# Holding unweighed expert blocks while the routing is computed, and new places for key and quantisation work

### What is the reference?

```
x += attention0(ln(x), ctx) @ Wc + bc      # stage A0
x += moe8(ln(x))                           # F0: softmax router, top 2 of 8 experts of 176, plus shared
x += attention1(ln(x), ctx)                # A1
x += moe32(ln(x))                          # F1: sigmoid router, 4 of 8 groups, top 8 of 32 experts of 128, plus shared
x += attention2(ln(x) @ Wq, ctx @ Wkv) @ Wout   # A2, causal, has keys of its own
x += ternary_ffn(ln(x))                    # F2: weights quantised in groups of 64, then rms norm
x += attention3(ln(x), ctx)                # A3
x += moe8(ln(x))                           # F3: sigmoid router, top 2 of 8, plus shared

# moe*: sum over experts e of w[token, e] * (silu(x @ gate_e) * (x @ up_e)) @ down_e
```

### Which lines change?

The product of silu and up goes unweighed into a ring of six SBUF slots (AV), and the weighing is an operation of its own afterwards, into bank B6; the down products of all routed stages gather in B5. Tables say at which step of the stage a block's weights are spread (BETWEEN the gate and the up matmuls, or AFTER them) and at which step its down product is made (DOWNS): blocks 2 to 4 are held, then two blocks a step are taken until the lag is two again. The steps, from the function below:

```diff
-H_START, H_EVERY, W_START = 12, 3, 32
-TQ_F0, TQ_A1, TQ_F1 = 2, 5, 1
+H_START, H_EVERY, W_START = 11, 3, 32
+TQ_F0, TQ_A1, TQ_F1 = 1, 5, 3
...
-TURN_AT = 3
+TURN_AT = 4
+HELD = 6
...
+def blocks_of_step(n):
+    between, after, downs = [], [], []
+    spread, down = 2, 2
+    for i in range(n + LAG):
+        between.append([])
+        after.append([])
+        downs.append([i - 2] if i in (2, 3) else [])
+        if i > TURN_AT:
+            ready = spread
+            if spread < min(i, n):
+                between[i], after[i] = [spread], [spread + 1]
+            elif spread < n:
+                between[i] = [spread]
+            spread += len(between[i] + after[i])
+            while down < min(ready, i - LAG + 1) and len(downs[i]) < 2:
+                downs[i].append(down)
+                down += 1
+    return between, after, downs
...
-KEYS1_AT = 3
-KEYS2_AT = 4
-KEYS2_UNITS = range(KEYS2_AT + 4, KEYS2_AT + 4 + 3 * UNITS, 3)
+KEYS1_AT = 8
+KEYS2_AT = 1
+KEYS2_UNITS = range(9, 9 + 3 * UNITS, 3)
...
-QUANT_AT = {F0: (range(KEYS1_AT, KEYS1_AT + 2 * TQ_F0, 2), 0),
-            F1: (range(KEYS2_UNITS[-1] + 3, KEYS2_UNITS[-1] + 3 + 4 * TQ_F1, 4), TQ_F0 + TQ_A1)}
+QUANT_AT = {F0: (range(KEYS1_AT - 1, KEYS1_AT - 1 + 2 * TQ_F0, 2), 0),
+            F1: (range(KEYS2_UNITS[-1] + 2, KEYS2_UNITS[-1] + 2 + 3 * TQ_F1, 3), TQ_F0 + TQ_A1)}
...
             def experts(f, to_stats=None):
+                def mul(i):
+                    n = f.step + i
+                    dve.wait_ge(S.sil, n + 1)
+                    dve.wait_ge(S.gu, n + 1)
+                    if f is F2:
+                        ge(dve, S.al, n - 1)
+                    dst = AV[:, n % HELD] if routed(f) else hidden(f, i)
+                    nc.vector.tensor_tensor(dst, B[2 + n % 2][:, 0:T], SIL[:, n % 3], ALU.mult).then_inc(S.mul, 1)
+
                 def weigh(i):
 
                     n = f.step + i
-                    dve.wait_ge(S.sil, n + 1)
+                    dve.wait_ge(S.mul, n + 1)
                     dve.wait_ge(S.wb, routed_at(f, i) + 1)
-                    nc.vector.tensor_tensor(SIL[:, n % 3], B[4][:, 0:T], SIL[:, n % 3], ALU.mult).then_inc(S.sw, 1)
...
+                    dve.wait_ge(S.al, n - 1)
+                    nc.vector.tensor_tensor(hidden(f, i), B[4][:, 0:T], AV[:, n % HELD], ALU.mult).then_inc(S.sw, 1)
...
                     for bank, side, signal in ((B[n % 2], 0, S.gate), (B[2 + n % 2], 1, S.gu)):
-                        if side == 1 and routed(f) and i > TURN_AT:
-                            weights_to_hidden(i if i > TURN_AT + 1 else TURN_AT)
-                        if side == 1:
+                        if side == 1 and routed(f):
+                            for b in step_table(BETWEEN, f, i):
+                                weights_to_hidden(b)
+                            ge(pe, S.mul, n - 1)
+                        elif side == 1:
                             ge(pe, S.al, n - 1)
```

More of the change, by code:

```diff
@@ L115 @@
 LOW_BY_DVE = range(4, 6)
-H_START, H_EVERY, W_START = 12, 3, 32
-TQ_F0, TQ_A1, TQ_F1 = 2, 5, 1
+H_START, H_EVERY, W_START = 11, 3, 32
+TQ_F0, TQ_A1, TQ_F1 = 1, 5, 3
 BEFORE_A2 = TQ_F0 + TQ_A1 + TQ_F1
-ORDER = {"A0": with_others(with_others(order(2), [("H", i, 0) for i in range(4)] + [("L", 0, 0)] + [("H", i, 0) for i in LOW_BY_DVE],
+ORDER = {"A0": with_others(with_others(order(2), [("H", i, 0) for i in range(4)] + [("L", 0, 0)] + [("H", i, 0) for i in range(LOW_BY_DVE[0], 8)],
                                        H_START, H_EVERY), [("W", i, 0) for i in LOW_BY_DVE], W_START, 2),
@@ L154, with step_table @@
 GRAIN = 16
-TURN_AT = 3
+TURN_AT = 4
+HELD = 6
 FIRST_SPLIT = 6
 EARLY = RING - AHEAD
+def blocks_of_step(n):
[16 more added lines that the diff above has]
+    return between, after, downs
+BETWEEN, AFTER, DOWNS = zip(blocks_of_step(NB8), blocks_of_step(NB32))
+def step_table(table, f, i):
+    return table[f is F1][i] if 0 <= i < f.n + LAG else []
 LIN_N = {"gate0": 8, "wc": 256, "router1": 32, "wq": 256, "wkv": 512, "wout": 256, "gate3": 8}
@@ L236, in build @@
         R8 = [sb(f"R8_{i}", [P, NT, 8]) for i in range(6)]
+        PAIRS = sb("PAIRS", [P, 2, NT, 16])
         R1 = sb("R1", [P, NT])
@@ L267, in build @@
         WT = sb("WT", [P, T], F32R)
-        sb("UNUSED", [P, 10 * BANK - 12 * T])
+        AV = sb("AV", [P, HELD, T])
+        sb("UNUSED", [P, 10 * BANK - 12 * T - HELD * T])
         with ExitStack() as lw_stack:
@@ L293, in out_at @@
         def out_at(name):
-            return mm_at(name)
+            return sum(NT for p in PRODUCTS[:PRODUCTS.index(name)] if p not in FFN)
         def routed_at(f, i):
@@ L303, in down_bank, with hidden @@
         def down_bank(f, t):
-            return B[5][:, bass.ts(t, D)] if f is F1 else B[6 + t][:, 0:D]
-        def hidden(n):
-            return B[2 + n % 2][:, T:2 * T]
+            return B[5][:, bass.ts(t, D)] if routed(f) else B[6 + t][:, 0:D]
+        def hidden(f, i):
+            n = f.step + i
+            if not routed(f):
+                return B[2 + n % 2][:, T:2 * T]
+            return AV[:, n % HELD] if i < 2 else B[6][:, bass.ts(n % 2, T)]
         def low_done(idx):
@@ L365, in _ @@
                 weights(idx)
-                if idx == FIRST_SPLIT - 1:
+                if idx == RING - 1:
                     sp.wait_ge(S.lwl, 1)
@@ L509, in experts @@
                 for i in range(f.n):
-                    ahead = f.w + i + AHEAD
-                    if FIRST_SPLIT <= ahead < NW and not (f is not F0 and i < EARLY):
-                        split_low(ahead)
+                    for b in step_table(DOWNS, f, i - 1):
+                        if f.w + b + RING < NW:
+                            split_low(f.w + b + RING)
                     if f is F1:
@@ L522, in _ @@
             values("A0")
+            whose_hidden()
             for idx in range(FIRST_SPLIT):
@@ L531, in _ @@
                 nc.gpsimd.tensor_tensor(X[:, t], X[:, t], BC[:], ALU.add).then_inc(S.wcb, 1)
-            zero_keys("A1")
-            values("A1")
+            for idx in range(FIRST_SPLIT, RING):
+                split_low(idx)
             group_ones()
@@ L537, in _ @@
                 root(1, t)
-            whose_hidden()
+            zero_keys("A1")
+            values("A1")
             experts(F0)
@@ L705, in hidden_high @@
                     n = f.step + i
-                    act.wait_ge(S.mul, n + 1)
+                    if routed(f) and i >= 2:
+                        act.wait_ge(S.sw, routed_at(f, i) + 1)
+                    else:
+                        act.wait_ge(S.mul, n + 1)
                     if f is F2:
                         ge(act, S.ss, i - 1)
-                        nc.scalar.activation(SQ[:, i % 2], hidden(n), ACT.Square).then_inc(S.sq, 1)
+                        nc.scalar.activation(SQ[:, i % 2], hidden(f, i), ACT.Square).then_inc(S.sq, 1)
                     ge(act, S.dn, n - 2)
-                    nc.scalar.copy(AH[:, n % 3], hidden(n)).then_inc(S.ah, 1)
+                    nc.scalar.copy(AH[:, n % 3], hidden(f, i)).then_inc(S.ah, 1)
                 def token_weights():
@@ L718, in experts @@
                     silu(i)
-                    if routed(f) and i == 2:
+                    if not routed(f):
+                        hidden_high(i)
+                        continue
+                    for b in step_table(AFTER, f, i - 1):
+                        hidden_high(b)
+                    if i in (1, 2):
+                        hidden_high(i - 1)
+                    for b in step_table(DOWNS, f, i - 1):
+                        if f.w + b + RING < NW:
+                            split_high(f.w + b + RING)
+                    if i == TURN_AT:
                         token_weights()
-                    if routed(f) and FIRST_SPLIT <= f.w + i + AHEAD < NW and not (f is not F0 and i < EARLY):
-                        split_high(f.w + i + AHEAD)
-                    hidden_high(i)
+                    for b in step_table(BETWEEN, f, i):
+                        hidden_high(b)
                     if f is F0 and i == KEYS1_AT:
-                        keys("A1", B[5])
+                        keys("A1", B[7])
                     for stage, c in quant_stages(f, i):
@@ L848, in mark, with of_taken @@
                 link(last)
-                link(nc.vector.tensor_scalar(chosen, rest, REPLACED, None, ALU.is_equal))
+            def of_taken(out, rest, v):
+                link(nc.vector.scalar_tensor_tensor(out=out, in0=rest, scalar=REPLACED, in1=v, op0=ALU.is_equal, op1=ALU.mult))
             def share(v, n):
@@ L864, in route_of_8 @@
                 soft = f is F0
[L865 to L871, removed]
+                if part == 0 and soft:
+                    dve.wait_ge(S.ln_mm, mm_at("F0") + 1)
+                    of_all = B[5][:, 0:NT * 8].rearrange("p (t n) -> p t n", t=NT)
+                    link(nc.vector.tensor_reduce(R1[:], of_all, AX, ALU.max))
```

(116 more changed lines are left out.)

33 lines of the change are left out of this document (13 added, 20 removed).

### What did one profiled run look like?

How to read it: one execution, slowest core, us unless ns; L and a number is a source line. 1 busy time by engine, 2 the same in 40 slices (tenths; PEclk the granted TensorE clock), 3 DMA queues, 4 the chain that set the end, 5 groups by cost and what they waited for, 6 DMA issues and landing times.

```text
span 371.5 us, 6642 instructions; the slowest of 8 cores (366.6 to 371.5 us)
## 1 busy us (share of the span) xinstructions
PE 316.4 (85%) x2297; PEld 265.2 (71%) x2297; DVE 227.5 (61%) x558; ACT 206.3 (56%) x422; POOL 173.4 (47%) x168
## 2 busy tenths in 40 slices
PE   7867868869757869599999989978789999979996
PEld 5636857769534438489999989856568965558996
DVE  4657444786879844754454775668755477545654
ACT  3791437547259853156677756379734428733741
POOL 4297453467944630056999748704625030000830
PEclk9985976999868987969999989999969999999999
DMA  7527021644002230024455645501004000000200
GB/s 177 162 86 207 23 81 56 189 126 136 22 8 66 65 133 0 1 86 126 137 169 169 176 147 172 170 2 57 2 1 129 0 3 0 2 3 0 86 0 31
DMA packets 12114, 29.80 MB, mean 80 GB/s; under 512 B 1840, under 2 KB 2480, under 8 KB 11952
## 3 DMA queue, kind: packets, MB, share of 16 engines
q1 hardware_dynamic: 12080, 29.37, 26.5%
HBM read 29.10 MB, written 0.26 MB: 79 GB/s over the span
## 4 chain that ended last, share of the span: by engine, by line
PE 58%; DVE 22%; ACT 10%; issue 7%; DMA 1%; POOL 1%; DVEq 0%; SPq 0%; ACTq 0%
PE B L1316 13%; PE B L1318 6%; PE B L1127 5%; PE B L1120 5%; PE B L1121 4%; PE B L1122 4%; PE B L1209 3%; PE B L1196 2%; DVE QK L964 2%; PE B L1233 2%; PE B L1218 2%; PE B L1337 2%; DVE QX L987 2%; DVE XN L782 2%; DVE QK L962 2%
## 5 line engine op out<-in xcount | busy, mean ns | idle before, releaser
L463 POOL TENSOR_TENSOR WL<-WS,WH 128x768 fp32r<-128x768 f32 x60 | 110.0, 1845 | 82.4 <-ACT WH L578 82.3
L1316 PE MATMUL B<-XT,WH 128*128 128x256 f32 x496 | 111.5, 295 | 3.8 <-DVE AL L1046 3.0
L1316 PEld LDWEIGHTS B<-XT,WH 128*128 128x128 f32 x496 | 88.4, 198 | 5.7 <-DVE AL L1046 4.2
L1318 PE MATMUL B<-XT,WL 128*128 128x256 f32 x248 | 66.7, 290 | 0.0
L578 ACT CAST WH<-WS 128x768 fp32r<-128x768 f32 x62 | 51.7, 837 | 1.7 <-DMA WS<-wb 1.7
L711 ACT CAST AH<-B 128x256 fp32r<-128x256 f32 x70 | 26.1, 372 | 44.9 <-DVE B L1040 44.9
L1046 DVE TENSOR_TENSOR AL<-B,AH 128x256 fp32r<-128x256 f32 x70 | 29.7, 424 | 33.0 <-ACT AH L711 33.0
L1318 PEld LDWEIGHTS B<-XT,WL 128*128 128x128 f32 x248 | 48.8, 197 | 0.1
L1029 DVE TENSOR_TENSOR SIL<-B,SIL 128x256 f32<-128x256 f32 x56 | 23.6, 422 | 33.5 <-ACT SIL L702 24.3
L987 DVE TENSOR_REDUCE QX<-B 128x4 fp32r<-128x512 f32 x48 | 31.6, 687 | 14.9 <-PE B L1209 14.4
L702 ACT ACTIVATE SIL<-B 128x256 f32<-128x256 f32 x70 | 27.1, 387 | 18.0 <-PE B L1316 15.7
(11 more groups left out here) (202 smaller groups left out, 603.1 us busy)
## 6 DMA issues: line engine op xcount, KB each, us to landing
WS<-wb SPq DMA_DIRECT2D x62, 384.0 KB, 3.5
QA<-qw SPq DMA_DIRECT2D x12, 256.0 KB, 3.1
LWRAW<-lw SPq DMA_DIRECT2D x1, 1072.0 KB, 11.8
X<-x SPq DMA_DIRECT2D x2, 128.0 KB, 2.7
out<-X SPq DMA_DIRECT2D x2, 128.0 KB, 1.8
BC<-bias_c SPq DMA_DIRECT2D x1, 128.0 KB, 9.9
CTX<-ctx SPq DMA_DIRECT2D x1, 64.0 KB, 3.6
BR<-bias_r SPq DMA_DIRECT2D x1, 16.0 KB, 10.3
```

The lines of the kernel that those rows point to most:

```text
L463: nc.gpsimd.tensor_tensor(WL[:, idx % RING], WS[:, idx % RAW], WH[:, idx % RING].bitcast(F32), ALU.subtract).then_inc(S.wlo, 1)
L1316: last = nc.tensor.matmul(bank[:, 0:T], WH[:, k, at], x, start=first, stop=final)
L1318: nc.tensor.matmul(bank[:, 0:T], WL[:, k, at], x, start=False, stop=False)
```

### What were the times without the change?

| | |
|---|---|
| device time, median of 3 (lowest to highest) | 372.84 us (372.38 to 384.52) |
| the profiled execution: its own time, span of its slowest core | 373.25 us, 371.5 us |
| TensorE matmul busy | 316.4 us, 85% |
| VectorE busy | 227.5 us, 61% |
| ScalarE busy | 206.3 us, 56% |
| GpSimd busy | 173.4 us, 47% |
| chain that ended last | PE 58%, DVE 22%, ACT 10%, issue 7% |
| granted TensorE clock, mean of the eight cores | 0.920 to 0.939 |

### What happened to the run time?

The edit cost 0.51% of the run time.

The changed kernel takes 376.22 us median of 15 runs (373.38 to 382.37), the kernel before, run beside it, 373.41 us. The ratio of the two is 1.0051, 95% interval 1.0026 to 1.0076 (it leaves out the runs in which one die was held at a lower clock, which both medians include): 0.5% slower, where 366 us, 1.8% faster, was forecast.

A forecast was written before the change was run, and what follows sets the result against it. TensorE was taken to bind F1's undisturbed stretch, waiting elsewhere for VectorE's routing. Terms F1 start -6, F0 -6, F3 -1.5, chunks +8, A2 -2, A0 +0.5 gave -7: 366.0 us against 372.84, range 357 to 373.

The forecast's parts named there:

- F1's start gains 6 us: First 15.1 us of F1 and 160 to 175 us: of 9.8 us lost, 4 stay lost, so 6 gained.
- the catch-up of the held blocks: F1's start: held blocks taken two a step, five VectorE operations each, giving some back; 4 of 9.8 us still lost.
- Two more chunks cost 8 us in F1: F1: three quantisation chunks for one; the existing one costs 35 matmuls, 4 us, so two more add 8 us.
- the ring would not shield the next block from this: F1: one bank still carries the weights, and the next block waits for the weighing that now follows the product.
- F0 gains 6 us from the hole and one chunk fewer: F0: TensorE waits 2.8 us for key build, 6.6 for weighing; filled hole and one chunk fewer give about 6.
- most of the build's wait return: F0: key build leaves the routing path but takes VectorE as long at block 7; most of its 2.8 us wait returns.
- F3 gains 1.5 us: F3, the last routed expert stage (335 to 371 us): the change gains 1.5 us.
- A2 loses a chunk, 2 us: A2: one quantisation chunk fewer, its VectorE work partly on the stage's path, gains 2 us.
- A0 gets two more splits, 0.5 us: A0: two more weight splits cost 0.5 us.
- a way to end slower, about 376 us: Whole kernel: catch-up stalls TensorE as long as the hole did and each chunk costs a fresh low-clock spell; about 376 us.
- Its first two terms: Slower ending, F1: the start gains nothing, and the chunks cost 10 us.
- its third: Slower ending, F0: the stage gains only 2 us.

### Why was the prediction wrong?

The change holds two things, and the runs part them. The chunk counts alone (1, 5, 3, 3 in F0, A1, F1, A2 for 2, 5, 1, 4), put into the old kernel, made it 1.1% slower: F1 went from 96.75 to 106.9 us, F0 fell by 5.3 and A2 by 1.3. All the rest (the ring, the shorter routing, the places of the keys), measured at these same counts, is worth 0.6%, about 2.2 us. So the main cause of the slower kernel is the two more chunks in F1; with two of F1's three chunks put into A2, the changed kernel's F1 went from 105.4 to 96.2 us and the whole from 0.5% slower to 0.8% faster than before. And the main cause of the miss is the rest: the prediction charged the two chunks nearly what they cost, but counted on a gain at F1's start that does not reach the stage's end.

**F1's start gains 6 us: right for the start, wrong for the stage. This is the step that failed.** Block 12 of F1 came 7.0 us earlier on the slowest core (5.2 in the median of the cores), and the start ran at a granted clock of 1.00 where it had been 0.85 to 0.88. The held blocks do fill most of the routing hole. But at equal chunk counts the whole of F1 is only 1.4 us shorter (106.88 us in the old kernel with the chunks moved, 105.44 in the changed one); with one chunk in F1 it is 96.2 us, against 96.75 and 99.2 in two old kernels with the same F1 work. The prediction subtracted the catch-up of the held blocks and then let the gain stand to the end of the stage. The runs show what took it: from block 12 to 22, where A2's own keys are built at their new places, F1 took 25.6 us and not 24.4, and the step from block 22 to 23 took 5.6 us and not 2.1, in which TensorE waits 2.3 us for ScalarE's last copy of the own keys. That wait is also there, with 2.4 us, when F1 has one chunk. With the chunks begun one block later the step took 3.3 us and F1 fell by 2.65 us on the four cores compared. The rest of the give-back was not isolated. By the Trainium skill, TensorE: Matmul & The Clock Gate, Part 1, the array's clock is set by how busy it has been, 1.2 GHz when it has idled and 2.4 GHz when busy; the trace agrees, since the stretch fell out of full speed behind the old hole and not with most of the hole filled.

**Two more chunks cost 8 us in F1: about right in size, the mechanism half seen.** They cost 9.2 us in the changed kernel and 7.7 in the old one with the same chunks in F0 and A1 (10.1 against the unchanged old kernel). The prediction took a chunk's VectorE time from the trace as the size of the work, and about half of it is waiting: a bf16 operation that needs 0.43 us was booked with up to 2.09, when it met GpSimd's 1.85 us split of a weight block. With these splits cut to 32 of 768 columns beside the chunks, twelve such operations took 5.9 us instead of 12.2, F1 fell by 6.7 us and the kernel was 1.6% faster than before. That the ring would not shield the next block from this was forecast, and the like cost with and without the ring agrees. By the Trainium skill, SBUF — State Buffer, section "SBUF: two separate sides", VectorE and GpSimd share one pair of ports as an exclusive lock, which a VectorE operation takes when it has two SBUF inputs (against a GpSimd operation that reads SBUF) or runs in a two-port mode; the trace agrees for the bf16 operations, and for the products that read PSUM, which keep 0.42 us.

**F0 gains 6 us from the hole and one chunk fewer: the size right (5.15), by luck, the source wrong.** The old kernel with one chunk fewer in F0 had an F0 of 50.3 and of 51.6 us in two runs; the changed one had 50.45, and 51.7 with the chunks of the second of these runs. The chunk gave all of it; what the filled hole gave was taken back by the catch-up (two blocks a step, 4.1 us each instead of 2.25) and the key build, whose step took 5.3 us. The prediction let most of the build's wait return; what it should have let return is the whole gain of the hole.

**F3 gains 1.5 us: wrong, 0.45 us, within the spread of the cores (41.6 to 42.8 us before).** TensorE's waits at its hole were 1.4 us in all before, and 2.0 us of waits stand behind it now: what was filled came back in the catch-up.

**A2 loses a chunk, 2 us: 1.3. A0 gets two more splits, 0.5 us: none of it seen (36.0 and 35.8 us).** A chunk's price in A2 rises with the number: from four chunks to five A2 grew by 4.4 us in the old kernel, from three to five by 5.3 in the changed one.

**No term for A1: missed, both ways.** Its program is the same, yet it took 47.2 to 48.0 us on all cores before and 43.2 to 43.7 on five of eight after (45.5 on one), but still 47.7 on the two slowest, which set the time. The reason is a chance of a fraction of a microsecond: in the old kernel one of VectorE's normalisations began 0.15 us behind GpSimd's zeroing of A2's keys (3.5 us) on every core and took 3.4 us instead of 0.34. With the zeroing moved from A1's start into F0, A1 was at most 44.8 us on every core and the kernel 0.6% faster than before, where the change is 0.5% slower. So the change stood to gain 4 us that the slowest cores did not get.

**The sum, -7 us, against +0.5%.** The chunks alone (+1.1%) and the rest at the same counts (-0.6%) make the +0.5%. With one chunk in F1 and five in A2 the same rest is worth 1.5%; there the median F1 gives 3.0 us instead of 1.4, and A1 gives 3.0 us where the slowest cores of the changed kernel got nothing. How much of the difference each of the two makes was not separated. The prediction also named a way to end slower, about 376 us (no gain at F1's start, chunks +10, F0 only -2); with its other terms these add up to 378. Its first two terms were near what F1 as a whole showed, its third was not: F0 gained 5.15.

### What carries over to other kernels?

Before background work is moved into a stage because VectorE looks idle there, read the shortest and the longest duration of its operations in the trace, and what GpSimd does in that stage: a 0.43 us operation that takes 1.9 us in some places is waiting, though it is booked as busy, and it will wait again wherever it is put beside a busy GpSimd. Filling a stall in an in-order pipeline is worth only what the catch-up leaves; compare stages at equal background work before the filling is given the credit, and at the stage's end, not at its start. With eight cores and a slowest-core metric, look at each stage on every core: a gain that the slowest cores do not share moves nothing.

### What did the runs show of the hardware?

- VectorE waits for whole instructions of GpSimd, and is booked as busy while it waits. A 128x512 bf16 tensor_tensor took 0.43 us alone and up to 2.09 beside a 1.8 us GpSimd subtraction, and a 128x128 f32 tensor_scalar took 0.34 us alone and 3.73 beside a 3.5 us GpSimd memset, which only writes. Operations with one operand in PSUM kept 0.42 us.
- Fractions of a microsecond decide it. A normalisation that began 0.61 us before the memset took 0.57 us; one that began 0.14 us before it took 3.73 and ended with the memset, and its core ended 9.7 us later than the other in the same execution (4.5 of them in A1).
- The clock follows: over the 52 us from 84 to 136 us the core with the long A1 was granted 0.87, the one with the short A1 0.93, and moving the memset ended the difference in length, so the clock was not its cause.
